# One transformer block on one core: both natural score pairs between the two transposed pairs of a step, operand rows interleaved by feature, modulation computed inside the attention block

## The edit

Three things change. `stage_0` and the block that loads the constants go: the modulation becomes jobs in PREPARE, one row product of 512 columns first and two behind the first rope features, then transposes and four products that spread the gates over the partitions; its weights lie in a part of `v` not yet in use. The weights of attention come packed by the host, in fewer transfers, and are issued from ScalarE's queue beside those of SyncE; each engine waits for them only where it first uses them. In `load_operands` the 16 rows of one part go to every third partition instead of 16 neighbouring ones; the set of rows in a contraction is the same. In the loop over the steps the order on TensorE becomes transposed pair 0, natural pair 0, natural pair 1, transposed pair 1, values.

```diff
-def stage_0(nc, d, gate_all, mod_all):
...
-            sp.dma_start(wmod[:], d["wmod"].rearrange("(k p) n -> p k n", p=P)).then_inc(loaded, 16)
-            sp.dma_start(cT[:], d["cT"].rearrange("(k p) b -> p k b", p=P)).then_inc(loaded, 16)
-
-        @block.scalar
-        def _(act):
-            act.wait_ge(loaded, 32)
-            nc.scalar.activation(sT[:], cT[:], ACT.Silu).then_inc(silu_ready, 1)
-
-        @block.tensor
-        def _(pe):
-            pe.wait_ge(silu_ready, 1)
-
-            for m, part in enumerate((0, 1, 3, 4)):
-                for f in range(2):
-                    for k in range(2):
-                        o = part * E + f * P
-                        last = nc.tensor.matmul(ps[:, 0, (m * 2 + f) * B:(m * 2 + f + 1) * B], wmod[:, k, o:o + P],
-                                                sT[:, k, :], start=(k == 0), stop=(k == 1))
-            last.then_inc(cols_ready, 1)
-
-            pe.wait_ge(wide_ready, 1)
-            for b in range(B):
-                for g, part in enumerate((2, 5)):
-                    for k in range(2):
-                        last = nc.tensor.matmul(ps[:, 1 + b, g * E:(g + 1) * E], s_wide[:, k, b, :],
-                                                wmod[:, k, part * E:(part + 1) * E], start=(k == 0), stop=(k == 1))
-                last.then_inc(rows_ready, 1)
...
-PREPARE = []
+PREPARE = [("modr", 0), ("modc", 0)]
 for b_ in range(B):
     if b_ == 0:
         PREPARE += [("xt", 0, c, f) for c in range(NC) for f in range(2)]
     PREPARE += [("lat", b_, c) for c in range(NC)]
     PREPARE += [("rope", b_, k) for k in (2, 3)]
+    if b_ == 0:
+        PREPARE += [("modr", 1), ("modr", 2), ("modc", 1)] + [("gate", b) for b in range(B)]
...
+        wmod = v[:, 2:4].rearrange("p b t h e -> p (b t h e)")[:, 0:2 * 6 * E].rearrange("p (k n) -> p k n", k=2)
+        mod_row = probs[0:B, 0].rearrange("p h n -> p (h n)")
+        sel = probs[0:B, 0, 3, :].rearrange("p (b m) -> p b m", b=B)
+        mag, sign2 = proj[0:B, 0], proj[0:B, 1]
+        gate_row = out_raw[0:B, :].rearrange("p (g n) -> p g n", g=2)
...
             load_x(0)
+            sp.dma_start(cos_t[:], d["cos"]).then_inc(w_loaded, 16)
+            sp.dma_start(sin_t[:], d["sin"]).then_inc(w_loaded, 16)
+            sp.dma_start(wmod[:, :, 2 * E:6 * E],
+                         d["wmod"][:, 2 * E:6 * E].rearrange("(k p) n -> p k n", p=P)).then_inc(wmod_rest, 16)
             load_x(1)
-            sp.wait_ge(w_set, 1)
-
-            def load(dst, src):
-                sp.dma_start(dst, src).then_inc(w_loaded, 16)
-
-            load(w_lat[:, :, 0:64], d["wq"].rearrange("(k p) n -> p k n", p=P))
-            load(w_lat[:, :, 64:128], d["wkv"].rearrange("(k p) n -> p k n", p=P))
-            load(w_qr[:], d["wqr"].rearrange("(k p) n -> p k n", p=P))
-            load(w_kr[:], d["wkr"].rearrange("(k p) n -> p k n", p=P))
-            load(w_c[0:64, 0, :], d["wqc"])
-            load(w_c[64:128, 1, :], d["wkc"])
-            load(w_v[64:128, :], d["wv"])
-            load(w_o[:], d["wo"].rearrange("(k p) n -> p k n", p=P))
-            load(bias[0:64, 0:1], d["bq"].unsqueeze(1))
-            load(bias[64:128, 0:1], d["bkv"].unsqueeze(1))
-            for i, n in enumerate(("bqc", "bkc", "bqr", "bkr")):
-                load(bias[:, 1 + i:2 + i], d[n].unsqueeze(1))
-            load(bv_row[:], d["bv"].unsqueeze(0).broadcast_to([P, E]))
-            load(bo_row[:], d["bo"].unsqueeze(0).broadcast_to([P, E]))
-            load(cos_t[:], d["cos"])
-            load(sin_t[:], d["sin"])
-            sp.wait_ge(w_set, 2)
...
                 for part in range(PARTS):
                     for base in range(2):
-                        rows = slice(64 * base + HD * part, 64 * base + HD * (part + 1))
+                        rows = slice(64 * base + part, 64 * base + ROWS, PARTS)
                         for op, kind, half in ((op_k, 1, part % 2), (op_q, 0, part // 2)):
                             src = scratch[b, kind, half, features, :].rearrange("(a h d) s -> h d a s", h=2, d=HD)[base]
                             sp.dma_start(op[rows, slot].bitcast(F32), src).then_inc(ops_loaded[slot], 16)
...
-            act.wait_ge(w_loaded, 16 * N_WLOAD)
+            act.dma_start(cT[:], d["cT"].rearrange("(k p) b -> p k b", p=P)).then_inc(c_loaded, 16)
+            act.dma_start(wmod[:, :, 0:2 * E],
+                          d["wmod"][:, 0:2 * E].rearrange("(k p) n -> p k n", p=P)).then_inc(wmod_loaded, 16)
+            act.dma_start(ident[:], d["ident"]).then_inc(ident_loaded, 16)
+            act.dma_start(w_lat[:], d["w_lat"].rearrange("(k p) n -> p k n", p=P)).then_inc(w_loaded, 16)
+            act.dma_start(w_qr[:], d["wqr"].rearrange("(k p) n -> p k n", p=P)).then_inc(w_loaded, 16)
+            act.dma_start(w_kr[:], d["wkr"].rearrange("(k p) n -> p k n", p=P)).then_inc(w_loaded, 16)
+            act.dma_start(bias[:], d["bias"]).then_inc(w_loaded, 16)
+            act.dma_start(w_c[:], d["w_c"]).then_inc(w_loaded, 16)
+            act.dma_start(w_v[:], d["w_v"]).then_inc(w_loaded, 16)
+            act.dma_start(bv_row[:], d["bv"].unsqueeze(0).broadcast_to([P, E])).then_inc(w_loaded, 16)
+            act.wait_ge(c_loaded, 16)
+            nc.scalar.activation(sT[:], cT[:], ACT.Silu).then_inc(silu_ready, 1)
+            act.dma_start(w_o[:], d["wo"].rearrange("(k p) n -> p k n", p=P)).then_inc(w_late, 16)
+            act.dma_start(bo_row[:], d["bo"].unsqueeze(0).broadcast_to([P, E])).then_inc(w_late, 16)
...
+            def modulation_row(r):
+
+                job = ("modr", r)
+                dve.wait_ge(dve_full, DVE_NO[job] + 1)
+                nc.vector.tensor_copy(mod_row[:, r * BANK:(r + 1) * BANK], ps[0:B, dve_bank(job), :]).then_inc(dve_done, 1)
+
+            def modulation_columns(half):
+
+                job = ("modc", half)
+                dve.wait_ge(dve_full, DVE_NO[job] + 1)
+                for m in range(2):
+                    src = ps[:, dve_bank(job), 2 * B * m:2 * B * (m + 1)].rearrange("p (f b) -> p b f", b=B)
+                    last = nc.vector.tensor_scalar(mod_all[:, :, 2 * half + m, :], src, float(m), None, ALU.add)
+                last.then_inc(dve_done, 1)
+
+            def gate_rows():
+
+                row = mod_row[:, 0:6 * E].rearrange("p (g x n) -> p g x n", g=2, n=E)[:, :, 2, :]
+                dve.wait_ge(ident_loaded, 16)
+                nc.vector.tensor_copy(sel, ident[0:B, 0:B].unsqueeze(2).broadcast_to([B, B, P])).then_inc(sel_ready, 1)
+                dve.wait_ge(dve_done, DVE_NO["modr", 2] + 1)
+                nc.vector.tensor_scalar(mag, row, -1.0, 0.25, ALU.mult, ALU.max).then_inc(gate_chain, 1)
+                nc.vector.tensor_scalar(sign2, row, 0.0, 2.0, ALU.is_ge, ALU.mult).then_inc(gate_chain, 1)
+                dve.wait_ge(gate_chain, 2)
+                nc.vector.tensor_tensor(mag, row, mag, ALU.max).then_inc(gate_chain, 1)
+                dve.wait_ge(gate_chain, 3)
+                nc.vector.scalar_tensor_tensor(gate_row, sign2, -1.0, mag, ALU.add, ALU.mult).then_inc(gate_chain, 1)
+
+            def copy_gate(b):
+
+                job = ("gate", b)
+                dve.wait_ge(dve_full, DVE_NO[job] + 1)
+                nc.vector.tensor_copy(gate_all[:, :, b, :], ps[:, dve_bank(job), :].rearrange("p (g n) -> p g n", g=2)
+                                      ).then_inc(dve_done, 1)
...
             layer_norm(0)
+            modulation_row(0)
             normalise_input(0)
+            modulation_columns(0)
             layer_norm(1)
             normalise_input(1)
-            dve.wait_ge(w_loaded, 16 * N_WLOAD)
-            for job in PREPARE:
+            for job in PREPARE[2:]:
+                if job[0] == "modr":
+                    modulation_row(job[1])
+                if job[0] == "modc":
+                    gate_rows()
+                    modulation_columns(job[1])
+                if job[0] == "gate":
+                    copy_gate(job[1])
...
-            pe.wait_ge(w_loaded, 16 * N_WLOAD)
-            pe.wait_ge(w_set, 4)
...
+            def modulation_row(r):
+                job = ("modr", r)
+                if r == 0:
+                    pe.wait_ge(silu_ready, 1)
+                    pe.wait_ge(wmod_loaded, 16)
+                if r == 1:
+                    pe.wait_ge(wmod_rest, 16)
+                dve_slot_free(job)
+                for k in range(2):
+                    last = nc.tensor.matmul(ps[0:B, dve_bank(job), :], sT[:, k, :], wmod[:, k, r * BANK:(r + 1) * BANK],
+                                            start=(k == 0), stop=(k == 1))
+                last.then_inc(dve_full, 1)
+
+            def modulation_columns(half):
+                job = ("modc", half)
+                if half == 0:
+                    pe.wait_ge(ident_loaded, 16)
+                pe.wait_ge(dve_done, DVE_NO["modr", 2 * half] + 1)
+                dve_slot_free(job)
+                for i in range(4):
```

(95 more changed lines are left out.)

2 lines of the change are left out of this document (added).

## The program it belongs to

```python
# x: (4, 1024, 256) float32, c: (4, 256), 16 heads of 16 features
mod = (_silu(L0_c) @ L0_wmod).reshape(L0_c.shape[0], 6, 1, -1)
sa, ca, ga, sb, cb, gb = (mod[:, 0], mod[:, 1], mod[:, 2], mod[:, 3], mod[:, 4], mod[:, 5])
ga = (2 * (ga >= 0) - 1) * jnp.maximum(jnp.abs(ga), 0.25)
gb = (2 * (gb >= 0) - 1) * jnp.maximum(jnp.abs(gb), 0.25)
h = _layernorm(x, axis=-1) * (1 + ca) + sa
x = x + ga * attn(h)
h = _layernorm(x, axis=-1) * (1 + cb) + sb
x = x + gb * ffn(h)          # 2 shared and 8 routed experts, top 2
...
# attn(x)
cq = _gelu(x @ wq + bq)
q_c = cq @ wqc + bqc
q_r = x @ wqr + bqr
ckv = _gelu(x @ wkv + bkv)
k_r = x @ wkr + bkr
k_c = ckv @ wkc + bkc
v = (ckv @ wv + bv).reshape(b, s, H, HD).transpose(0, 2, 1, 3)
q_r = _apply_rope(q_r, cos, sin)
k_r = _apply_rope(k_r, cos, sin)
q = _gelu(jnp.concatenate([q_c, q_r], axis=-1)).reshape(b, s, H, HD).transpose(0, 2, 1, 3)
k = _gelu(jnp.concatenate([k_c, k_r], axis=-1)).reshape(b, s, H, HD).transpose(0, 2, 1, 3)
scores = jnp.einsum('bhqd,bhkd->bhqk', q, k) * scale
scores = jnp.where(causal[None, None], -jnp.inf, scores)
attn = jax.nn.softmax(scores, axis=-1)
out = jnp.einsum('bhqk,bhkd->bhqd', attn, v)
out = out.transpose(0, 2, 1, 3).reshape(b, s, E)
return out @ wo + bo
```

## Where the time went without the edit

| | |
|---|---|
| time, median of 3 runs | 1343.89 us (1336.78 to 1356.39) |
| profiled execution | 1332.35 us, span 1330.6 us, granted clock 0.905 |
| PE busy | 1128.5 us, 85% of the span |
| DVE busy | 748.0 us, 56% |
| ACT busy | 485.5 us, 36% |
| POOL busy | 352.5 us, 26% |
| DMA | 93.51 MB, mean 70 GB/s |

### Profiler output for the unedited kernel

How to read it: one execution, slowest core, us unless ns; L and a number is a source line. 1 busy time by engine, 2 the same in 40 slices (tenths; PEclk the granted TensorE clock), 3 DMA queues, 4 the chain that set the end, 5 groups by cost and what they waited for, 6 DMA issues and landing times. The chain is left out here.

```text
span 1330.6 us, 18367 instructions
## 1 busy us (share of the span) xinstructions
PE 1128.5 (85%) x6832; PEld 659.9 (50%) x6832; DVE 748.0 (56%) x1166; ACT 485.5 (36%) x1013; POOL 352.5 (26%) x265
## 2 busy tenths in 40 slices
PE   4463488999999999999999998717998999999997
PEld 4232233344344344444444432305877777778786
DVE  3652357666665667667656750146456555565553
ACT  0132333566645556555555645301211112111110
POOL 0342343010000100011000100136644544545554
PEclk9686686899999999999999967857999999999999
DMA  1578733043332433453431000043113032031120
GB/s 53 162 150 148 169 135 127 2 80 49 50 65 46 71 40 40 64 97 50 50 43 45 30 1 1 16 144 119 65 48 112 0 110 109 1 111 64 33 96 17
DMA packets 55020, 93.51 MB, mean 70 GB/s; under 512 B 7940, under 2 KB 38980, under 8 KB 53924
## 3 DMA queue, kind: packets, MB, share of 16 engines
q1 hardware_dynamic: 54948, 92.54, 29.9%
HBM read 66.57 MB, written 25.30 MB: 69 GB/s over the span
## 5 line engine op out<-in xcount | busy, mean ns | idle before, releaser
L655 DVE TENSOR_REDUCE top<-ps_attn 128x2 f32<-128x1024 f32 (+3 forms) x384 | 362.4, 958 | 167.4 <-PE ps_attn L812 124.2
L563 ACT ACTIVATE probs<-ps_attn 128x512 f32<-128x512 f32 (+3 forms) x768 | 335.4, 491 | 254.3 <-PE ps_attn L840 200.8
L1366 PE MATMUL ps_ffn<-h_parts,w_in 128*128 128x512 f32 x960 | 244.2, 405 | 5.4 <-DVE hidden L1258 5.3
L1366 PEld LDWEIGHTS ps_ffn<-h_parts,w_in 128*128 128x128 f32 x960 | 180.9, 194 | 46.0 <-DVE hidden L1258 6.7
L836 PE MATMUL ps_attn<-op_q,op_k 50*128 50x512 f32 (+3 forms) x768 | 175.6, 454 | 31.4 <-ACT probs L563 28.4
L808 PE MATMUL ps_attn<-op_k,op_q 48*128 48x512 f32 (+3 forms) x768 | 167.7, 433 | 11.3 <-DVE top L655 5.4
L856 PE MATMUL ps_attn<-probs,v 128*17 128x512 f32 (+3 forms) x1536 | 168.7, 512 | 0.0
L1150 ACT ACTIVATE act_g<-ps_ffn 128x512 f32<-128x512 f32 x80 | 47.8, 598 | 322.3 <-PE ps_ffn L1366 322.3
L836 PEld LDWEIGHTS ps_attn<-op_q,op_k 50*128 50x128 f32 x768 | 74.0, 189 | 160.9 <-ACT probs L563 128.0
L1366 PE MATMUL ps_ffn<-w_out,hid_parts 128*128 128x256 f32 x960 | 140.1, 300 | 7.8 <-POOL hid_parts L1098 7.8
L489 POOL TENSOR_TENSOR x<-x,proj 128x512 f32<-128x512 f32 x16 | 20.3, 1268 | 476.0 <-DVE proj L702 476.0
(11 more groups left out here) (129 smaller groups left out, 909.9 us busy)
## 6 DMA issues: line engine op xcount, KB each, us to landing
qk_parts<-parts SPq DMA_DIRECT2D x32, 512.0 KB, 2.8
share<-combine_d SPq DMA_DIRECT2D x8, 2048.0 KB, 7.1
op_k<-qk_parts SPq DMA_DIRECT2D x96, 128.0 KB, 6.8
op_q<-qk_parts SPq DMA_DIRECT2D x96, 128.0 KB, 7.4
x<-in_x SPq DMA_DIRECT2D x6, 1024.0 KB, 9.5
x<-x SPq DMA_DIRECT2D x8, 512.0 KB, 3.3
x_b<-x SPq DMA_DIRECT2D x8, 512.0 KB, 5.5
res<-x SPq DMA_DIRECT2D x8, 512.0 KB, 4.7
```

The source lines that it names most:

```text
L563: nc.scalar.activation(probs[:, t % PB, h, 0:w], ps[:, act_bank(job), 0:w], ACT.Exp, scale=float(HD) ** -0.5).then_inc(act_done, 1)
L655: nc.vector.tensor_reduce(top[:, n % 2, kc, :, a * NT + i], ps[:, dve_bank(job):dve_bank(job) + 2, 0:width(s)], AX.X, ALU.max).then_inc(dv ...
L1366: last = nc.tensor.matmul(dst, stationary(a), moving(c), start=start and k == 0, stop=stop and k == 2, skip_group_check=True)
```

## Expected

The prediction named no single bound; it counted TensorE's late start and waits, leaving the last 480 us, the experts, untouched. Gains of 21, 22 and 5 us sum to 48, so 1344 less 48 gives 1296 us, range 1276 to 1318.

## On the chip

Faster: a run takes 3.8% less time than it did.

The kernel after takes 1295.29 us (median of 4 runs, 1286.2 to 1296.7), the kernel before 1344.4 us (median of 4, 1336.78 to 1356.39): a ratio of 0.9617, with a 95% interval of 0.9546 to 0.9688. The profiled execution of after took 1286.2 us (span 1284.2 us) at a mean granted clock of 0.920, that of before 1332.35 us at 0.905.

A forecast was written before the change was run, and what follows sets the result against it.

The forecast's parts named there:

- three mechanisms: x issued at once at the start, operand loads spread over 48 partitions, two natural pairs covering the wait inside a step.
- The start: Attention block's start: x issued at once, first transpose about 33 us sooner, part given back, net gain about 21 us.
- the price of the moved work: Behind the first rope features: modulation rows, transposes and gates, about sixteen passes in turn with VectorE, put at 12 us.
- The operand loads: TensorE's idle stretches before 117 and 151 us: spread loads up to twice as fast, each 10 to 12 us shorter, about 22 us.
- The steps: Steps' loop: two natural pairs cover the wait for exponentials inside a step, near 25 us over all steps; gain about 5 us.
- The way to end not faster: Steps: TensorE waits for reduction or exponential, 0.25 us in each of 192, costing 48 us; within 2%: 0.09, slower: 0.02.

## Looking back

### Why the prediction was right, and where two of its terms were not

**The outcome.** The forecast was 1296 us, from 1344 us; measured are 1295.3 us. The kernel is faster for four causes. In the profiled executions, 46.4 us apart, they are: the start, 12.3 us at the first features; shorter idle times of TensorE behind the operand loads, 14.2 us; shorter turns in the steps, 9.2 us; and 11.4 us in the last turns and the experts (7.9 and 3.5 us), where, most plainly in one turn, the kernel before ran at a lower granted clock; 0.7 us are lost again between the second and the third. The forecast's sum was 21 + 22 + 5 us and had no term for the clock. Two of its terms were too large by 9 and 8 us, one too small by 4 us, and the clock filled the gap: that the sum came out to 1 us is luck, while its three mechanisms are each shown by a run. These shares are those of one execution of each kernel; in a second profiled execution of the kernel after, 1305.5 us long, the lead at the first turn was 16.8 us instead of 25.8 us, with the granted clock at 0.50 from 220 to 240 us instead of 0.95.

**The start: the step that failed is the price of the moved work.** The prediction let TensorE's first transpose of x come 33 us sooner, and it came 34.8 us sooner, at 16.96 instead of 51.80 us. It then charged 12 us for the modulation rows, the transposes and the gates that TensorE must do behind the first rope products. They took 21.5 us, from 31.2 to 52.7 us. Leaving exactly this work out brought the first features from 56.2 to 32.7 us, the end of the second idle time 18 to 20 us forward, and the time from 1295.3 to 1279.5 us (11 us by the ratios), so most of it lies on the path. With the modulation and the weights put back as they were before and the other two changes kept, the kernel took 1310.9 us, 15.6 us more (21 us by the ratios). The charge was sixteen passes at the speed of neighbouring products, eight in 3.7 us, so 7.4 us, and what is left of the 12 us, 4.6 us, for taking turns with VectorE. TensorE's work took 11.3 us and its waits for VectorE 10.2 us. The first was too small because the gates' eight passes took 7.16 us, at the lower level of the granted clock; TensorE had been busy for 4.4 of the 14 us before them (start and end, length, busy time and count of PE, PEld, DVE, ACT and POOL, granted clock, DMA share, GB/s):

```profile
31.00:45.00 14.00, 4.38 (x13) 0.87 (x12) 11.93 (x11) 0.00 (x0) 5.24 (x3) 0.86 0.00 1
45.00:53.00 8.00, 7.38 (x10) 2.67 (x11) 2.93 (x7) 0.00 (x0) 0.00 (x0) 0.50 0.00 0
```

The second was too small because the work is a chain of round trips with VectorE: 2.5 us for the second rope product to leave its bank, and 6.3 us of TensorE idle while VectorE prepares the rows of the gates. In that chain two instructions took 2.36 and 2.55 us where the next of the same size took 0.41 us, beside GpSimd's additions of two SBUF operands. The Trainium skill, page "SBUF — State Buffer", section "Who interferes with whom", has GpSimd and VectorE share one pair of SBUF ports, which a copy or a tensor_scalar may take whole; the trace agrees in that each of the two long ones ends 0.2 to 0.3 us behind one of GpSimd's two sums of 2.4 us, and no run here takes the sums away.

**The operand loads: right in mechanism, too large in size.** The prediction said that the loads into 16 neighbouring partitions were slow for their place, and that spread over 48 they would go up to twice as fast, worth 10 to 12 us in each of two idle times. They shrank by 6.1 and 7.2 us, from 28.8 to 22.7 and from 21.6 to 14.5 us; in five other profiled executions with every third partition the second was 16.0 to 17.0 us, a gain of 5 to 6 us. With the rows put back to neighbours alone, the idle times were 28.8 and 22.2 us again and the kernel took 1318.4 us, so the rows are the cause. But in windows that hold only these loads they ran at 160 GB/s against 118 before: 1.36 times, not twice. With every fourth partition the same transfers ran at 207 GB/s, and there the 0.64 us between two issues became the bound. These runs show that the rows' places set the rate, not which of the two counts, the number of partitions that the rows span or how evenly they fall on the ways in. The Trainium skill, page "SBUF — State Buffer", section "Door 1: The DMA port swizzle (why `[64,N]` ≈ `[32,N]`)", gives each group of four partitions one of 8 ports per half, with groups 32 apart on the same port. By that rule 16 neighbours lie four to a port on four ports; every third partition of 48 puts three on some ports and one on others; every fourth puts two on each of eight. An estimate from these counts of the Trainium skill's page, if the fullest port sets the time, is a rate in the ratio 4 to 3, or 1.33 times, for every third, and the trace agrees with 1.36; for every fourth it is twice, 236 GB/s from the 118 of before, and the trace shows 207 at the bound of the issues. So the counts speak for evenness.

**The steps: right, a little small.** Two natural pairs between the transposed pairs were to cover the wait for the exponentials inside a step, and VectorE's double banks were to hold; 5 us were forecast. The wait ahead of the full-width transposed scores fell from 11.2 to 3.6 us in 300 us (over the 600 us of steps the 11.2 us come to 22 us, not the forecast's 25), TensorE idled 1.4 us ahead of the natural scores, and an undisturbed turn inside a batch takes 35.4 instead of 36.0 us; over thirteen turns, those across batches included, it is 9.2 us. With only the old order put back the turns are 36.0 us again.

**The way to end not faster didn't occur.** Bunching was to make TensorE wait 0.25 us in each step. What it added is 1.4 us in 300 us ahead of the natural scores, and over all its work TensorE's idle time in such 300 us fell from 11.9 to 7.2 us.

**The clock.** The granted clock has two levels, 1.2 and 2.4 GHz. By the means of 0.905 and 0.920 it was at the lower one for some 250 us of the profiled execution of before and 205 us of that of after, and this differs from execution to execution: 10 us of time go with 0.01 of the mean granted clock. The kernel after ran at 0.908 to 0.920 in the first comparison; the kernel before ran at 0.905 when profiled, and at 0.878 to 0.904 in eight later executions on another occasion. In the profiled executions the plainest case is the last full turn of the steps, which the kernel before passed mostly at the lower level with TensorE busy all the time; in the kernel after the fall came behind it:

```profile
769.00:784.00 15.00, 14.71 (x93) 5.70 (x92) 10.07 (x9) 6.51 (x17) 0.00 (x0) 0.77 0.00 1
784.00:800.00 16.00, 15.57 (x86) 5.87 (x84) 7.84 (x13) 9.07 (x17) 0.00 (x0) 0.58 0.00 1
```

```profile
727.00:743.00 16.00, 15.61 (x128) 6.67 (x126) 10.67 (x12) 8.86 (x24) 0.00 (x0) 1.00 0.01 3
743.00:757.00 14.00, 13.45 (x106) 5.79 (x104) 9.96 (x16) 9.98 (x21) 0.00 (x0) 1.00 0.01 2
```

This term is measured, its cause isn't settled: TensorE was busy, and no run here says why the clock fell. With the old order put back alone, the time rose by 35 us against the kernel after in one comparison and by 21 us, or 15 us by the ratios of the two to the kernel before, in a second one on one chip. Turns account for 9 us of it; most of the rest goes with half-clock stretches, which also occur with the new order. An estimate from the second comparison, with 10 us for each 0.01 of clock, leaves 10 us between the two at the same clock. Whether the old order makes the stretches likelier stays open.

### What to carry to other kernels

A small job that is moved into a queue is priced by its round trips with the other engine and by the clock of a stretch with little work, not by its passes: here 21.5 us instead of 12 us, and most of it on the path. For loads into few partitions, count the rows of one transfer in each group of four partitions, with groups 32 apart counted together (the port map cited above), and lower the largest count: neighbours, every third and every fourth gave 118, 160 and 207 GB/s. When parts of a change are undone one at a time in a kernel whose clock wanders, compare turns and idle times in the traces first, since the times of the parts (35, 23 and 16 us here) add up to more than the whole of 49 us.

### What the runs showed of the hardware that was not expected

- A DMA issue on SyncE's queue costs more with its rows on every third partition than on neighbouring ones: 0.59 us of the issuing queue instead of 0.42 us for the same 128 KB (0.64 against 0.47 us from one issue to the next, so 24 issues take 15.3 us instead of 11.2 us).
- VectorE's cast of a mask, 128x128, took 5.76 us beside GpSimd's 7.35 us memset in the kernel before; in the kernel after GpSimd itself makes that cast in 0.29 us.
- TensorE fell to the lower clock in the midst of steady work, and not only behind idle time: with the old order of a step on the kernel after, the granted clock was 0.57 in 380 to 410 us, with TensorE busy for 29.48 us of them.
